# Attention scores and weighted values as four 64 by 64 tiles of TensorE, with the outputs summed from two banks and VectorE's work put in another order

## The chip, the core and the metric

The kernel runs on one core of a Trainium2 chip. The metric is the time of one launch in microseconds (us), as a median over runs. Five engines work side by side, each through its own list of instructions in order: TensorE (PE in the rows; its weight loads are listed as PEld), VectorE (DVE), ScalarE (ACT), GpSimd (POOL) and SyncE (SP), which starts the transfers. They wait for each other by semaphores. TensorE writes into PSUM, eight banks of 512 float32 columns on 128 partitions; the other tensors live in SBUF.

## The reference, cut to what matters

A decoder layer over 32 batches of 256 rows of 256 channels: linear attention, cross attention, and a layer of eight experts with a router, each followed by a layer norm. The change is in the cross attention: 16 heads of 64 channels, 256 queries, and 256 + 77 = 333 keys (the side input, masked, and a grid, unmasked).

```python
k_new = concat([keys @ Wk.T + bk, key_grid @ Wgk.T + bgk])      # 333 keys
v_new = concat([values @ Wv.T + bv, key_grid @ Wgv.T + bgv])
att = einsum('bhqd,bhdk->bhqk', q, k_new) * scale               # scores
att = softmax(where(mask, -inf, att[..., :256]) ++ att[..., 256:])
out = einsum('bhqk,bhkd->bhqd', att, v_new)                     # product with the values
return out.reshape(b, 256, 1024) @ Wo.T + bo
```

## The kernel before

The program has three parts: `prepare` (weights split into a rounded part and a remainder, the grid's keys and values into DRAM), `attention_and_router`, and `experts`. The middle part is the long one, and all of the change is in it. It goes over the batches in periods: period p computes the cross attention of batch p, the linear attention of batch p + 1 ("front") and the router of batch p - 1 ("route"). A period has eight steps j = 0 to 7, one for each pair of heads, so there are 256 steps in all. I call the tiles m = 0 to 3 of a step: m = 2t + i is query half t of head i of the pair.

What TensorE does in step j, in this order (function `period` under `block.tensor`):

- `scores(p, j)`: four products, one for each m. A head has 64 channels, so its operands fill only 64 of the 128 rows of the array. Head 0 uses the upper half of the rows and head 1 the lower, each with 128 columns. Each m writes a bank of its own, `score[m]`.
- `weighted_values(p, j - 1)`: the product of the step before with the values. Its contraction runs over 333 keys in three blocks (128, 128, 77 rows), and its result has 64 columns for each head: two tiles of 128 rows by 64 columns, both written into the second half of the bank `proj`.
- `others(p, j)`: work of the front and the router, in the score banks that VectorE has emptied (`fill` waits for that, `clear` makes the next scores wait until the last reader of a bank is done).
- `transposes(p, j, m)` of the probabilities into the banks `prt[m % 2]`, with `queries(p, j + 1)` after m = 1, and `output(p, j - 1)` (with Wo, into the bank `o_proj`) and `keys(p, j + 2)` after m = 2.

A float32 product of TensorE shows as two matmul records and two weight loads, as the rows show; the records of two tiles that don't overlap in the array run side by side.

ScalarE takes the exponentials (L964), copies the transposed probabilities out of `prt` into `prob_t` (L971), copies queries and keys (L950, L945) and rounds the output of the weighted values from `proj` into `o_t_hi` (`round_output`, L977), between the exponentials of m = 2 and m = 3. VectorE adds the mask to the scores and takes their minimum (L1080), inverts the sums (L1086), multiplies the tiles m = 1 and m = 3 by them (`weigh`, L1091), and takes the remainder of the rounded output, `proj` minus `o_t_hi` (`output_rest`, L1096). Behind that come the router's pieces: `residual` in step 1, `attended` in step 2 (L1068, L1057, L1061, L1173), `tokens` in step 3, `choice` in 6, `top_weight` in 7. Then the inversion and the weighing of m = 3, and then the front's pieces: `key_features` in step 1, `query_features` in step 2 (L1102, L1103, ending with L1115, which makes `lin_kv`), `linear_out` in step 3 (ending with L1126). GpSimd weighs the tiles m = 0 and m = 2 (L1346), turns the mask into numbers (L1320) and adds biases (L1351). The order is written out by hand in the four `period` functions; each engine waits where an instruction's semaphore asks for it.

In `scores`, tile m of the step waits for the last reader of bank m: in step 3 that is `feature_ready` for m = 1 and 2 and `lin_kv_ready` for m = 3, in step 4 `lin_a_ready` for m = 1 and 2.

## Time and profile before

| what | value |
|---|---|
| median of 3 runs | 2576.64 us (2576.52 to 2577.27) |
| the profiled execution, its time | 2576.09 us |
| the profiled execution, its span | 2574.2 us |
| TensorE busy | 97% of the span |
| VectorE, ScalarE, GpSimd busy | 66%, 64%, 57% |

The span is the stretch from the first to the last instruction that the profiler saw; the execution's own time is 1.9 us longer. The median of the unprofiled runs lies 0.55 us above the profiled execution. The busy time of TensorE is the union of its matmul records, whose ends are modelled, so that 97% does not mean that the array computes at its peak: where the next matmul can only start late, the modelled tail of the one before covers most of the gap. What tells is the distance from one start to the next.

### The profile page before, as it was taken

How to read it: one execution, taken by the hardware profiler on the slowest of the kernel's cores; microseconds unless marked ns; L12 is line 12 of the kernel's file. 1: busy time of each engine (PE TensorE's matmuls, PEld its weight loads, DVE VectorE, ACT ScalarE, POOL GpSimd, SP SyncE). 2: the span in 40 equal slices, each digit the busy share in tenths (PEclk: the TensorE clock that was granted, in tenths of full speed). 3: DMA queues.
4: the chain of work that ended last, by engine and by line, in shares of the span. 5: the costliest groups of instructions: out<-in, count | busy, mean ns of one | idle time of the engine just before them, and what ended most of it. 6: DMA issues, size and time to landing. Idle time of an engine off the chain costs nothing. (4 is left out here: it accounts for less than half of the span.)

```text
span 2574.2 us, 65045 instructions
## 1 busy us (share of the span) xinstructions
PE 2488.4 (97%) x17808; PEld 1997.2 (78%) x17808; DVE 1698.3 (66%) x6293; ACT 1655.0 (64%) x4561; POOL 1468.7 (57%) x1446
## 2 busy tenths in 40 slices
PE   8979999999999999999999999999999999994998
PEld 6767777777877777778777777777878777773997
DVE  3336667676676766766666676677766767664775
ACT  3337666676666666666666666666666666663664
POOL 1225666666666666666666666666666666662122
PEclk9989999999999999999999999999999999997999
DMA  8624111111111111111111111111111111111342
GB/s 264 227 93 131 49 50 51 43 42 39 49 49 46 44 47 45 48 45 42 47 44 45 44 45 41 44 44 40 41 32 43 45 42 41 42 57 71 115 172 71
DMA packets 119967, 165.41 MB, mean 64 GB/s; under 512 B 55574, under 2 KB 69910, under 8 KB 117742
## 3 DMA queue, kind: packets, MB, share of 16 engines
q1 hardware_dynamic: 106350, 142.77, 18.6%
q0 software_dynamic: 6656, 11.93, 1.3%
q10 hardware_dynamic: 6912, 10.10, 1.1%
q8 instruction: 25, 0.41, 0.1%
q14 instruction: 24, 0.20, 0.0%
HBM read 115.83 MB, written 58.03 MB: 68 GB/s over the span
## 5 line engine op out<-in xcount | busy, mean ns | idle before, releaser
L1346 POOL TENSOR_SCALAR prob<-prob,inv_total 128x333 f32<-128x333 f32 x512 | 598.2, 1176 | 615.5 <-DVE inv_total L1086 615.5
L1080 DVE CUSTOM_DVE_ANT_0 masked<-score,mask_add 128x333 f32<-128x333 f32 x1024 | 476.1, 503 | 521.4 <-PE score L779 507.2
L964 ACT ACTIVATE prob<-masked,low 128x333 f32<-128x333 f32 x1024 | 576.4, 564 | 251.7 <-DVE low L1080 251.7
L971 ACT ACTIVATE prob_t<-prt 128x384 f32<-128x384 f32 x1024 | 474.3, 492 | 92.5 <-PE prt L803 89.9
L803 PE MATMUL prt<-consts,prob 128*128 128x128 f32 x3072 | 466.0, 274 | 6.5 <-POOL prob L1346 5.5
L817 PE MATMUL proj<-prob_t,v_s 128*64 128x256 f32 (+1 forms) x3072 | 388.6, 388 | 0.6 <-ACT prob_t L971 0.6
L803 PEld LDWEIGHTS prt<-consts,prob 128*128 128x128 f32 x3072 | 355.9, 141 | 27.6 <-issue 8.2
L779 PE MATMUL score<-k_s,q_s 64*128 64x333 f32 x2048 | 364.4, 468 | 0.0
L817 PEld LDWEIGHTS proj<-prob_t,v_s 128*64 128x64 f32 (+1 forms) x3072 | 198.0, 136 | 191.9 <-issue 117.2
L1320 POOL TENSOR_SCALAR mask_add<-mask_in 128x1024 bf16<-128x1024 uint8 x256 | 274.0, 1070 | 21.6
L1091 DVE TENSOR_SCALAR prob<-prob,inv_total 128x333 f32<-128x333 f32 x512 | 271.4, 530 | 18.2
L779 PEld LDWEIGHTS score<-k_s,q_s 64*128 64x128 f32 x2048 | 183.3, 186 | 88.5 <-issue 42.7
L945 ACT ACTIVATE k_s<-proj 128x256 f32<-128x256 f32 x256 | 98.5, 385 | 217.3 <-PE proj L714 217.3
L964 ACT ACTIVATION_READ_ACCUMULATOR prob<-masked,low 128x1 f32 x1024 | 192.2, 188 | 0.0
L1086 DVE RECIPROCAL inv_total<-total 128x1 f32<-128x1 f32 x1024 | 160.7, 157 | 14.5 <-ACT prob L964 0.4
L714 PE MATMUL o_proj<-wo_hi,o_t_hi 128*128 128x256 f32 x512 | 165.3, 323 | 0.9 <-DVE o_t_lo L1096 0.9
L714 PE MATMUL proj<-x_t_hi,wq_hi 128*128 128x256 f32 x512 | 165.3, 323 | 0.0
L714 PE MATMUL proj<-f_t_hi,wk_hi 128*128 128x256 f32 x512 | 144.5, 282 | 0.8 <-ACT q_s L950 0.8
L714 PE MATMUL proj<-x_t_lo,wq_hi 128*128 128x256 f32 x512 | 144.0, 281 | 0.0
L714 PE MATMUL proj<-x_t_hi,wq_lo 128*128 128x256 f32 x512 | 143.9, 281 | 0.0
L714 PE MATMUL proj<-f_t_lo,wk_hi 128*128 128x256 f32 x512 | 143.8, 281 | 0.0
L714 PE MATMUL proj<-f_t_hi,wk_lo 128*128 128x256 f32 x512 | 143.8, 281 | 0.0
(215 smaller groups left out, 5707.8 us busy)
## 6 DMA issues: line engine op xcount, KB each, us to landing
mask_in<-in_mask SPq DMA_DIRECT2D x128, 256.0 KB, 2.7
v_s<-gv_dram SPq DMA_DIRECT2D x64, 154.0 KB
k_s<-gk_dram SPq DMA_DIRECT2D x256, 38.5 KB, 1.8
gk_dram<-wi_first ACTq DMA_DIRECT2D x40, 231.0 KB, 4.1
slots_dram<-row SPq DMA_DIRECT2D x16, 514.0 KB, 6.7
slots_in<-slots_dram SPq DMA_DIRECT2D x8, 1028.0 KB, 5.6
gv_dram<-wo_first SPq DMA_DIRECT2D x16, 512.0 KB
x_t_in<-in_x_t SPq DMA_DIRECT2D x32, 256.0 KB, 2.6
```

What stands on the lines that cost most here:

```text
L714: mm = pe.matmul(out, x[:, k], y[:, k], start=first and at == 0, stop=last and at == n - 1, **how)
L779: pe.matmul(score[m][:, 0:NK], q_s[half(i), j % RING, t * P:t * P + P], k_s[half(i), j % RING, :], start=True, stop=True).then_inc(score_f ...
L803: mm = pe.transpose(prt[m % 2][:, k * P:k * P + P], prob[:, m, k * P:k * P + P], ident)
L817: mm = pe.matmul(proj[half(i), S:2 * S], v_s[0:rows, k, h * DK:h * DK + DK], prob_t[0:rows, i, k, :], start=(k == 0), stop=(k == 2))
L945: act.activation(k_s[:, j % RING, 0:S], proj[:, 0:S], ACT.Copy).then_inc(k_ready, 1)
L964: act.activation(prob[:, m, 0:NK], masked[:, m, :], ACT.Exp, bias=low[:, c:c + 1], scale=-1.0, accum_out=total[:, c:c + 1]).then_inc(prob_ ...
L971: act.activation(prob_t[:, i, :, t * P:t * P + P], prt[m % 2][:, 0:PW].rearrange("p (k q) -> p k q", k=3), ACT.Copy).then_inc(prob_t_ready, 1)
L1080: dve.tensor_tensor_reduce(masked[:, m, :], score[m][:, 0:NK], mask_add[:, c % (4 * RING), :], -SCALE, 3e38, ALU.add, ALU.min, low[:, c:c ...
L1086: dve.reciprocal(inv_total[:, c:c + 1], total[:, c:c + 1]).then_inc(inv_ready, 1)
L1091: dve.tensor_scalar(prob[:, m, 0:NK], prob[:, m, 0:NK], inv_total[:, c:c + 1], None, ALU.mult).then_inc(dve_weighted, 1)
L1320: pool.tensor_scalar(mask_add[:, slot:slot + 4, 0:S], mask_in[:, u % 2, half_at:half_at + 4, :], MASKED, 1.0, ALU.mult, ALU.mult).then_inc ...
L1346: pool.tensor_scalar(prob[:, m, 0:NK], prob[:, m, 0:NK], inv_total[:, c:c + 1], None, ALU.mult).then_inc(pool_weighted, 1)
```

## The change

The parts of the change:

1. `scores`: every product is cut into two of 64 by 64, one for each half of the 128 queries of the tile (c = 0, 1). The two heads and the two halves make four tiles of the array. Both tiles m of a query half are now waited for together, ahead of the group, and the semaphore is raised at c = 1.
2. `weighted_values`: the contraction blocks are cut into two halves of 64 rows (r = 0, 1). The upper half adds up in `proj`, the lower in `prt[1]`. The third block now has all 128 rows, of which 51 are zeros of `v_s`, set by a new memset of GpSimd ahead of everything; SyncE waits for it before its first load.
3. The two banks have to be added: ScalarE copies `prt[1]` into the new tile `o_part` (`copy_output`), VectorE adds it to `proj` into `o_sum` (`output_sum`), ScalarE rounds `o_sum`, now behind the exponential of m = 3 (`round_output`), and VectorE takes the remainder of `o_sum` (`output_rest`). The transposes of m = 1 wait for `o_copied`, since they write `prt[1]`; the queries wait for `o_summed`.
4. VectorE weighs m = 3 ahead of `output_rest` and of the router's pieces, no longer behind them.

```diff
@@ scores
-                        pe.matmul(score[m][:, 0:NK], q_s[half(i), j % RING, t * P:t * P + P],
-                                  k_s[half(i), j % RING, :], start=True, stop=True).then_inc(score_full, 1)
+                    stand(pe, pe_stood)
+                    for c in range(2):
+                        for i in range(2):
+                            mm = pe.matmul(score[2 * t + i][half(c), 0:NK],
+                                           q_s[half(i), j % RING, t * P + c * DK:t * P + c * DK + DK],
+                                           k_s[half(i), j % RING, :], start=True, stop=True)
+                            if c == 1:
+                                mm.then_inc(score_full, 1)
@@ queries
-                wait(pe, o_ready, PAIRS * b + j - 1)
+                wait(pe, o_summed, PAIRS * b + j - 1)
@@ transposes
+                if m == 1:
+                    wait(pe, o_copied, PAIRS * p + j)
@@ weighted_values
+                stand(pe, pe_stood)
                 for k in range(3):
-                    rows = KT_TILES[k]
                     for i in range(2):
                         h = 2 * j + i
-                        mm = pe.matmul(proj[half(i), S:2 * S], v_s[0:rows, k, h * DK:h * DK + DK],
-                                       prob_t[0:rows, i, k, :], start=(k == 0), stop=(k == 2))
+                        for r, ps in enumerate((proj[:, S:2 * S], prt[1][:, 0:S])):
+                            mm = pe.matmul(ps[half(i), :], v_s[half(r), k, h * DK:h * DK + DK],
+                                           prob_t[half(r), i, k, :], start=(k == 0), stop=(k == 2))
@@ ScalarE
+            def copy_output(b, j):
+                act.wait_ge(out_full, PAIRS * b + j + 1)
+                wait(act, o_summed, PAIRS * b + j)
+                act.activation(o_part[:, :], prt[1][:, 0:S], ACT.Copy).then_inc(o_copied, 1)
+
             def round_output(b, j):
-                act.wait_ge(out_full, PAIRS * b + j + 1)
-                act.activation(o_t[0][:, :], proj[:, S:2 * S], ACT.Copy).then_inc(o_rounded, 1)
+                act.wait_ge(o_summed, PAIRS * b + j + 1)
+                act.activation(o_t[0][:, :], o_sum[:, :], ACT.Copy).then_inc(o_rounded, 1)
@@ VectorE
+            def output_sum(b, j):
+                dve.wait_ge(o_copied, PAIRS * b + j + 1)
+                wait(dve, o_ready, PAIRS * b + j)
+                dve.tensor_tensor(o_sum[:, :], proj[:, S:2 * S], o_part[:, :], ALU.add).then_inc(o_summed, 1)
+
             def output_rest(b, j):
                 dve.wait_ge(o_rounded, PAIRS * b + j + 1)
-                dve.tensor_tensor(o_t[1][:, :], proj[:, S:2 * S], plain(o_t[0][:, :]), ALU.subtract
+                dve.tensor_tensor(o_t[1][:, :], o_sum[:, :], plain(o_t[0][:, :]), ALU.subtract
                                   ).then_inc(o_ready, 1)
@@ GpSimd, ahead of the periods
+            pool.memset(v_s[:, 2, :], 0.0)
             pool.memset(row[:, :, 0:2 * C + 1], 0.0)
```

What stands in a row on TensorE from the scores of step 3 to its first other work, before:

```order
L779 MATMUL score<-k_s,q_s 128x333 [waits q_ready,gk_loaded1,k_ready,masked_ready]
L738 REGISTER_ALU
L779 MATMUL score<-k_s,q_s 128x333 [waits feature_ready]
L738 REGISTER_ALU
L779 MATMUL score<-k_s,q_s 128x333 [waits feature_ready]
L779 MATMUL score<-k_s,q_s 128x333 [waits lin_kv_ready]
L812 REGISTER_ALU [waits prob_t_ready]
L817 MATMUL proj<-prob_t,v_s 64x256 [waits k_ready]
L817 MATMUL proj<-prob_t,v_s 64x256 x5
```

and of the changed kernel:

```order
L741 REGISTER_ALU [waits q_ready,gk_loaded1,k_ready,masked_ready]
L785 MATMUL score<-k_s,q_s 64x333 [waits feature_ready]
L785 MATMUL score<-k_s,q_s 64x333 x3
L741 REGISTER_ALU
L785 MATMUL score<-k_s,q_s 64x333 [waits feature_ready,lin_kv_ready]
L785 MATMUL score<-k_s,q_s 64x333 x3
L829 MATMUL proj<-prob_t,v_s 64x256 [waits k_ready]
L829 MATMUL prt<-prob_t,v_s 64x256
```

Twice as many products in each group (four rows become eight, and six become twelve, which alternate between `proj` and `prt`), and the wait for `lin_kv_ready` moves from the fourth score tile to the group of the third and fourth.

On VectorE, step 2, from the third inversion to the front's work, before:

```order
L1086 RECIPROCAL inv_total<-total 128x1 [waits prob_ready]
L1096 TENSOR_TENSOR o_t_lo<-proj,o_t_hi 128x256 [waits o_rounded]
L109 REGISTER_ALU [waits slots_zeroed,rows_free]
L1068 TENSOR_SCALAR row<-z,mv,rstd 128x256 [waits rstd_ready,scattered]
L1068 TENSOR_SCALAR row<-z,mv,rstd 128x256
...
L1174 TENSOR_SCALAR r_var<-r_mv 128x2
L1086 RECIPROCAL inv_total<-total 128x1 [waits prob_ready]
L1091 TENSOR_SCALAR prob<-prob,inv_total 128x333 [waits inv_ready]
L1101 REGISTER_ALU
L1102 TENSOR_SCALAR e_x<-e_x 128x256 [waits exp_ready]
```

and of the changed kernel:

```order
L1119 TENSOR_TENSOR o_sum<-proj,o_part 128x256 [waits o_ready,o_copied]
L1107 RECIPROCAL inv_total<-total 128x1 [waits prob_ready]
L1112 TENSOR_SCALAR prob<-prob,inv_total 128x333 [waits inv_ready]
L1123 TENSOR_TENSOR o_t_lo<-o_sum,o_t_hi 128x256 [waits o_rounded]
L109 REGISTER_ALU [waits slots_zeroed,rows_free]
L1089 TENSOR_SCALAR row<-z,mv,rstd 128x256 [waits rstd_ready,scattered]
...
L1201 TENSOR_SCALAR r_var<-r_mv 128x2
L1128 REGISTER_ALU
L1129 TENSOR_SCALAR e_x<-e_x 128x256 [waits exp_ready]
```

The sum is new, and the fourth tile's inversion and weighing stand ahead of the remainder and of the router's `attended` instead of behind it.

On ScalarE, step 6, before:

```order
L964 ACTIVATE prob,total<-masked,low 128x333 [waits prt_full,masked_ready]
L977 ACTIVATE o_t_hi<-proj 128x256 [waits out_full]
L962 REGISTER_ALU
L964 ACTIVATE prob,total<-masked,low 128x333 [waits prt_full,masked_ready]
L1010 ACTIVATE e_rel<-rel 128x16 [waits rel_ready]
...
L957 ACTIVATE v_s<-score 128x512 [waits out_full]
L971 ACTIVATE prob_t<-prt 128x3x128 [waits out_full,prt_full] x2
```

and of the changed kernel:

```order
L990 ACTIVATE o_part<-prt 128x256 [waits o_summed,out_full]
L974 REGISTER_ALU
L976 ACTIVATE prob,total<-masked,low 128x333 [waits prt_full,masked_ready]
L994 ACTIVATE o_t_hi<-o_sum 128x256 [waits o_summed]
L1027 ACTIVATE e_rel<-rel 128x16 [waits rel_ready]
...
L969 ACTIVATE v_s<-score 128x512 [waits out_full]
L983 ACTIVATE prob_t<-prt 128x3x128 [waits out_full,prt_full] x2
```

The rounding stands behind the last exponential and waits for VectorE's sum, and everything behind it on ScalarE waits with it.

## Rows read from the trace of the kernel before

**Rows 1.** The page: busy time and share of two engines; clock granted to TensorE.

```profile
PE 2488.4 (97%) x17808; PEld 1997.2 (78%) x17808; DVE 1698.3 (66%) x6293; ACT 1655.0 (64%) x4561; POOL 1468.7 (57%) x1446
...
PEclk9989999999999999999999999999999999997999
```

**Rows 2.** Timeline, TensorE in short windows of one step: start, us, operation, count.

```profile
1299.54 0.38 PE L803 MATMUL prt<-consts,prob 128*128 128x128 f32 x2
1299.85 0.55 PE L779 MATMUL score<-k_s,q_s 64*128 64x333 f32 x2
...
1300.51 0.73 PE L779 MATMUL score<-k_s,q_s 64*128 64x333 f32 x4
...
1300.79 0.45 PE L779 MATMUL score<-k_s,q_s 64*128 64x333 f32 x2
1301.17 0.44 PE L817 MATMUL proj<-prob_t,v_s 128*64 128x256 f32 x2
...
1301.44 0.14 PEld L817 LDWEIGHTS proj<-prob_t,v_s 128*64 128x64 f32 x1
```

**Rows 3.** Timeline, TensorE: the scores of step 3 and of step 4.

```profile
1351.19 1.67 PE L779 MATMUL score<-k_s,q_s 64*128 64x333 f32 x8
1352.79 1.52 PE L817 MATMUL proj<-prob_t,v_s 128*64 128x256 f32 x12
...
1358.79 1.39 PE L779 MATMUL score<-k_s,q_s 64*128 64x333 f32 x8
```

**Rows 4.** Timeline, VectorE in step 2 and into step 3.

```profile
1346.08 0.42 DVE L1096 TENSOR_TENSOR o_t_lo<-proj,o_t_hi 128x256 fp32r<-128x256 f32 x1
1346.42 1.12 DVE L1068 TENSOR_SCALAR row<-z,mv,rstd 128x256 f32<-128x256 f32 x2
...
1349.55 0.70 DVE L1091 TENSOR_SCALAR prob<-prob,inv_total 128x333 f32<-128x333 f32 x1
1350.17 0.28 DVE L1102 TENSOR_SCALAR e_x<-e_x 128x256 f32<-128x256 f32 x1
...
1351.48 0.49 DVE L1115 TENSOR_TENSOR lin_kv<-score,consts 128x136 f32<-128x136 f32 x2
```

**Rows 5.** Timeline, GpSimd in the same step 2.

```profile
1345.10 2.29 POOL L1346 TENSOR_SCALAR prob<-prob,inv_total 128x333 f32<-128x333 f32 x2 [3.40 <-DVE inv_total L1086]
1347.48 1.05 POOL L1320 TENSOR_SCALAR mask_add<-mask_in 128x1024 bf16<-128x1024 uint8 x1
1348.61 1.45 POOL L1351 TENSOR_TENSOR x_bias<-x,row_bias 128x256 f32<-128x256 f32 x2
```

**Rows 6.** Timeline, VectorE and GpSimd ahead of the first scores.

```profile
166.68 2.39 DVE L1068 TENSOR_SCALAR x<-z,l_mv,l_rstd 128x256 f32<-128x256 f32 x2 [0.91 <-POOL l_rstd L1295]
...
166.74 2.18 POOL L1320 TENSOR_SCALAR mask_add<-mask_in 128x1024 bf16<-128x1024 uint8 x2
```

**Rows 7.** Timeline, VectorE at the end of step 3 and the start of step 4.

```profile
1358.76 0.49 DVE L1126 TENSOR_TENSOR z<-score,lin_den 128x128 f32<-128x128 f32 x2
```

**Rows 8.** Timeline of step 6: VectorE, ScalarE, TensorE.

```profile
1380.65 0.40 DVE L1096 TENSOR_TENSOR o_t_lo<-proj,o_t_hi 128x256 fp32r<-128x256 f32 x1
1381.57 0.18 DVE L1198 TENSOR_TENSOR onehot<-consts,top_f 128x16 f32<-128x16 f32 x1
...
1379.47 0.36 ACT L977 ACTIVATE o_t_hi<-proj 128x256 fp32r<-128x256 f32 x1
...
1380.78 0.60 ACT L957 ACTIVATE v_s<-score 128x512 f32<-128x512 f32 x1 [0.29 <-PE score L714]
1381.46 0.87 ACT L971 ACTIVATE prob_t<-prt 128x384 f32<-128x384 f32 x2
...
1382.30 0.49 PE L803 MATMUL prt<-consts,prob 128*128 128x128 f32 x3
```

**Rows 9.** Timeline of step 7: VectorE's fourth mask, and TensorE's next work behind L817.

```profile
1387.41 0.08 DVE L1080 DVE_READ_ACCUMULATOR2_ANT low<- 128x1 f32 x1
...
1387.55 0.40 PE L900 MATMUL score<-onehot,consts 128*128 128x16 f32 x2 [0.24 <-DVE low L1080]
```

**Rows 10.** Timeline, GpSimd: the memset ahead of the periods.

```profile
145.20 0.95 POOL L1416 MEMSET row<- 128x1026 f32 x1 [27.16 <-POOLq L180]
```

More of the change, by code:

```diff
@@ L1023, in period @@
                     if j == 0 and route:
+                        copy_output(p - 1, PAIRS - 1)
+                    if j > 0 and attend:
+                        copy_output(p, j - 1)
+                    if attend:
+                        exponential(p, j, 3)
+                    if j == 0 and route:
                         round_output(p - 1, PAIRS - 1)
@@ L1026, in period @@
                         round_output(p, j - 1)
-                    if attend:
-                        exponential(p, j, 3)
                     others(p, j)
@@ L1241, in period @@
                     if j == 0 and route:
+                        output_sum(p - 1, PAIRS - 1)
+                    if j > 0 and attend:
+                        output_sum(p, j - 1)
+                    if attend:
+                        invert(p, j, 3)
+                        weigh(p, j, 3)
+                    if j == 0 and route:
                         output_rest(p - 1, PAIRS - 1)
```

12 lines of the change are left out of this document (6 added, 6 removed).

## The prediction, made before the changed kernel had run

> **What bounds the kernel now.** I read the page first: TensorE is busy for 97% of the span and its granted clock is full, 2.4 GHz, in the loop [rows 1]. VectorE, at 66%, can still set the end of single steps. The busy share hides what matters, so I went on to the timeline of TensorE and looked at distances from start to start. Within the scores two records start together, and the next two come 0.28 us later (1300.51, 1300.79), which is 333 columns at 2.4 GHz. In the product with the values it is 256/333 of that, 0.215. Against these steady distances three places in each step are late, all where the tile shape changes [rows 2]:
> - Transposes (128 by 128) to scores (64 by 128): the last of two transposes starts at about 1299.65, and with the 0.11 us between two of them its follower could start at 1299.76; the scores start at 1299.85, 0.09 late. Their second pair starts at 1300.51 - 0.28 = 1300.23, 0.38 after the first and not 0.28: the 128 columns of weights, loaded only after the change of shape, cost 0.10.
> - Scores to values (128 by 64): the last scores start at 1300.79, the follower could at 1301.07 and does at 1301.17: 0.10. Its second pair comes 0.27 later, not 0.215: 0.055 for 64 columns of weights, half of the 0.10 for 128.
> - Values to the 128 by 128 work: as large again, and the change leaves it alone.
>
> Then I read each step against the other engines: which waits of TensorE end late, and how close the others are. Two are there: step 3, where the scores take 1.67 us where step 4's take 1.39 [rows 3], since the fourth waits for `lin_kv`; and step 7, where TensorE stands 0.24 us or more for VectorE's fourth mask [rows 9].
>
> **What is taken from TensorE.** The work in the array stays: four tiles of 64 by 64 fill the same 128 by 128 as two of 64 by 128, so the scores keep 4 distances of 0.28 us and the product its 6 of 0.215 (the third block streams its 256 columns whether it has 77 rows or 128). What goes is the change of shape between them, with the weights exposed behind it, 0.10 + 0.055, and half of the exposed weights ahead of the scores, 0.05. That is **0.20 us a step**, if four tiles run side by side as two do now. This no row shows. For it: in [rows 2] two row tiles start together and two column tiles start together, at steady distances that the columns alone explain. I take no widening; a bound from the other side is below.
>
> The Trainium skill (TensorEngine Tiling (Array Packing), Key Properties) says that changing the tiling mode drains TensorE, while different tiles load and compute in parallel. The 0.09 and 0.10 us of [rows 2] agree with the first; for four tiles the trace has nothing.
>
> **What the others make of it, step by step.** In steps 0, 1, 2 and 5 TensorE's next waits have room for 0.2 us: the queries need the sum only about a microsecond after it is there. The new copy of ScalarE takes the place of the rounding (0.36 us, [rows 8]), the sum that of the remainder (0.42 us, [rows 4]), and the rounding and the remainder follow inside times in which both engines stood. 4 x 0.20 = 0.80 us a batch, of which step 2's share is counted with step 3.
>
> *Steps 2 and 3.* VectorE is nearly full here: it ends `lin_kv` at 1351.97, after step 3 has begun at 1351.19 [rows 3, 4]. Now the sum (0.42), the inversion and weighing of m = 3 (some 0.6 with its wait for the exponential) stand ahead: the first of the two L1068 starts at about 1347.4, not 1346.42. Right then GpSimd starts its mask (1347.48 in [rows 5], some 0.1 later behind a prolonged weighing). What that does stands in [rows 6]: two L1068 took 2.39 us beside two masks that took 2.18, where a pair takes 1.12 otherwise [rows 4], so a VectorE operation of this kind waits for GpSimd's mask. I let the first L1068 pass and the second wait for the mask's end, 1348.7 plus 0.15. The pair ends 1.3 us later than before. The statistics behind it are not held, and end at about 1350.1, where GpSimd's bias additions, ending at 1350.06 before and 1350.25 now, no longer hold much. In return the weighing of m = 3 (0.70 us there, held by those additions) is gone from its old place, so L1102 starts at 1350.3 to 1350.45 against 1350.17. `lin_kv` is ready at about 1352.15. Step 3 starts 0.20 earlier, at 1350.99; the second group of scores could run 0.61 later, at 1351.60, and waits till 1352.27; the product starts 0.56 later at 1352.83. Before, it started at 1352.79 and had its 0.055 of weights to load, so 1352.85. **Both steps together: 0.00.** All of step 2's gain is spent in step 3.
>
> *Step 4.* The same order in step 3 lets `tokens` meet the mask, and the last L1126, which ended at 1359.25 [rows 7], 0.2 before the third score needed it, ends some 0.15 later, while TensorE wants it earlier. I keep **0.10** of 0.20.
>
> *Step 6.* Here VectorE takes the norm of the front first and reaches the remainder only at 1380.65. Before, that held nobody; ScalarE had rounded at 1379.47 and gone on [rows 8]. Now ScalarE's rounding waits for the sum, which ends at 1381.02 (1380.65 - 0.05 + 0.42). Queued behind it: the router's exponential, v_s and the copies of the transposed probabilities. With 0.04 us for a semaphore and each instruction starting 0.1 before the one ahead of it ends: rounding (0.36) to 1381.42, the router's exponential (some 0.2) to 1381.53, v_s (0.60) from 1381.43 to 1382.03, the first copy (0.87 for an overlapping pair, so 0.5 alone) from 1381.93 to 1382.44. TensorE's third transposes need some 0.2 us more, for the semaphore and their weights: 1382.62. They would have started at 1382.30 - 0.20 = 1382.10. The stall is 0.52, so the step **loses 0.32**.
>
> *Step 7.* The fourth mask depends on the scores' end, which comes 0.04 sooner; the rest becomes wait [rows 9]. **0.04.**
>
> *Once.* The memset of 1024 columns costs what that of 1026 does, 0.95 us [rows 10], ahead of TensorE's first matmul of the periods. SyncE's wait delays first loads by some 2 us whose data the scores want 30 us later: nothing.
>
> **Sum.** Steps 0, 1, 5: 0.60; 2 and 3: 0.00; 4: 0.10; 6: -0.32; 7: 0.04; together 0.42 us a batch, 32 batches 13.4 us, less 0.95: 12.5 us. From the profiled execution's 2576.1 that gives 2563.6, and from the median, 0.55 above it, **2564**. Two thirds of the 51 us that TensorE is given (0.20 x 256) go to VectorE's and ScalarE's lateness.
>
> **Rivals.**
> 1. *The lock costs more; slower.* `output_rest` now reads two SBUF tensors instead of PSUM and SBUF. If it too waits for GpSimd's weighing, which ends at 1347.39 [rows 5] and some 0.15 later once the fourth weighing runs beside it, all that follows in steps 2 and 3 moves by another 0.3 to 0.4 us, twice: step 3 loses 0.35 more and step 4 another 0.35. Then a batch loses 0.28: +9 us, +1 once, **2587**. It decides from about 0.4 us of further lateness a batch. Against it: `onehot`, also two SBUF inputs, took 0.18 us beside GpSimd's weighing [rows 8], though it has 16 columns; for it, nothing that size is in the loop. The Trainium skill (SBUF — State Buffer, Who interferes with whom) says that a VectorE instruction with two SBUF inputs contends with a GpSimd instruction that reads SBUF; this rule speaks for this rival, and [rows 6] agree for the one-input form. Chance 0.20.
> 2. *Weights are not fetched ahead between scores and product* (more records queued, or the wait at 1300.5 for the last copy binds): 0.15 us less in steps 0, 1 and 5, in 3 and nearly in 4 (6 and 7 wait anyway): 0.70 a batch, which leaves -0.28, 2587. Chance 0.07.
> 3. *Four tiles widen each other or run two by two.* Ten distances a step: each 10 ns costs 26 us, and 5 ns eats the forecast's gain. 2580 to 2620, chance 0.10. Two by two, the ten distances double: 2.4 us x 256, over 3100; chance 0.03. For it: twice the records in each distance. Against: the two that run side by side in [rows 2] cost each other nothing.
> 4. *The stalls are smaller*: step 6's rounding or the second L1068 slip through. Half of them gone gives 2546, all but step 7's 2530. Chance 0.20.
> 5. The forecast, 2556 to 2572: 0.40.
>
> **The numbers.** A measurement of this kernel can tell about 0.2%, 5 us, from no change. Faster by more: the forecast but for its upper edge, and rival 4: 0.57. Within: 0.15, from the edges of the forecast and rivals 1 to 3. Slower: 0.28. The range goes from 2543 to 2592; outside are rival 3 beyond 2592 (0.08), and the far end of 4 (0.06).
>
> **What would show it.** After: the product's first records 0.28 us behind the last scores, second scores 0.33 after the first; L779's successor with distances of 0.28 in groups of four. Step lengths: 0.20 shorter in 0, 1, 2, 5; step 3 longer by 0.2; step 6 longer by 0.3 with a TensorE wait for ScalarE's copy; step 7 nearly as before. In step 2 the second L1068 held till the mask ends. The forecast is wrong if distances in groups of four exceed 0.285 and 0.22, if `output_rest` takes over 0.5 us, or if GpSimd's mask waits for VectorE instead.

## The result, and the profile after

The changed kernel takes **2631.29 us** (median of 4 runs, 2630.42 to 2633.15) beside 2576.58 of the kernel before in the same series: ratio 1.0214, 95% interval 1.0196 to 1.0231. It is 54.7 us slower, where 12.5 us less were predicted, and outside the range. The profiled execution has a span of 2628.6 us, against 2574.2.

From the page of the changed kernel, against [rows 1]: TensorE's busy time and share, the clock it was granted, and the two queues that fetch instructions (packets, MB, share).

```profile
PE 2470.9 (94%) x22928; PEld 1988.7 (76%) x22928; DVE 1791.9 (68%) x6549; ACT 1727.5 (66%) x4817; POOL 1476.5 (56%) x1447
...
PEclk9989999999999999999999999999999999997999
...
q14 instruction: 165, 1.35, 0.2%
q8 instruction: 29, 0.48, 0.1%
```

The same two rows for the kernel before:

```profile
q8 instruction: 25, 0.41, 0.1%
q14 instruction: 24, 0.20, 0.0%
```

TensorE is busy for 17.5 us less than before, and the clock is the same. It waits more. And q14 has 141 packets more. That row sits at 0.2% of the DMA engines' time and is easy to pass over; it names the cause.

**Step by step.** A period of the loop is one batch, eight steps. The length of a step is read on TensorE's timeline, from the first scores of one step to those of the next; the means below are of periods 3 to 28. "Placed" is experiment e5, the same code at another place in VectorE's program.

| step | before | changed | predicted | placed |
|---|---|---|---|---|
| 0 | 7.88 | 9.50 | -0.20 | 7.88 |
| 1 | 9.25 | 9.06 | -0.20 | 9.06 |
| 2 | 8.75 | 8.76 | with step 3: 0.00 | 8.76 |
| 3 | 7.60 | 7.60 | | 7.60 |
| 4 | 8.78 | 8.83 | -0.10 | 8.82 |
| 5 | 8.66 | 8.46 | -0.20 | 8.47 |
| 6 | 8.24 | 8.58 | +0.32 | 8.58 |
| 7 | 8.56 | 8.55 | -0.04 | 8.55 |
| period | 67.72 | 69.34 | -0.42 | 67.72 |

Nearly all of the loss is one number, step 0. It was not among the steps that the prediction worried about. The loop holds periods 2 to 30, so VectorE jumps back 28 times, not 31 times as the expectations count; periods 0, 1 and 31 are written out ahead of the loop and behind it.

**Step 0.** VectorE's timeline at the turn of a period, changed kernel (start, us, line, operation, idle before it in brackets):

```profile
1351.25 0.16 DVE L1247 TENSOR_TENSOR scatter_at<-slot_f,beyond 128x2 int32<-128x2 f32 x1
1354.90 0.51 DVE L1101 CUSTOM_DVE_ANT_0 masked<-score,mask_add 128x333 f32<-128x333 f32 x1 [3.49 <-issue]
```

and before:

```profile
1256.19 0.16 DVE L1220 TENSOR_TENSOR scatter_at<-slot_f,beyond 128x2 int32<-128x2 f32 x1
1258.61 0.51 DVE L1080 CUSTOM_DVE_ANT_0 masked<-score,mask_add 128x333 f32<-128x333 f32 x1 [2.26 <-PE score L779]
```

Before, the idle time ended with TensorE's score. Now it ends with "issue": nothing that the profile shows was waited for. The scores of this step had started at 1352.24, and before, the mask followed them by 1.02 us; here by 2.66, so it is 1.6 us late. The waits view has the sum of such times (total us, times, longest):

```profile
DVE masked L1101 <- issue: 84.2, 26, 3.9
```

The view of one line, here that of the loop itself, gives the engine's own queue (count, duration in ns, first and last start). Changed kernel:

```profile
L594 DVEq COMPARE_BRANCH  x1: 63/63/63, 1351.3 to 1351.3; - x1
...
L594 ACTq COMPARE_BRANCH  x1: 45/45/45, 1352.4 to 1352.4; - x1
...
L594 ACTq FUSED_REGOPS  x1: 50/50/50, 1352.7 to 1352.7; - x1
...
L594 DVEq FUSED_REGOPS  x1: 63/63/63, 1354.4 to 1354.4; - x1
```

Kernel before:

```profile
L590 DVEq COMPARE_BRANCH  x1: 56/56/56, 1256.3 to 1256.3; - x1
...
L590 DVEq FUSED_REGOPS  x1: 63/63/63, 1256.6 to 1256.6; - x1
```

From its branch at the loop's end to its next instruction VectorE takes 3.1 us (2.79 to 3.48 in 25 periods), before 0.28 in all of them. ScalarE's branch costs 0.24 in both kernels. In each period q14 moves five packets of 8192 bytes, the first 1.3 us behind VectorE's branch; before, it moves none from 355 us until the loop is over. VectorE fetches its loop anew.

**The terms that were predicted.** TensorE in step 1 of the changed kernel, in short windows, against [rows 2]:

```profile
1361.78 0.51 PE L785 MATMUL score<-k_s,q_s 64*64 64x333 f32 x4
1362.11 0.46 PE L785 MATMUL score<-k_s,q_s 64*64 64x333 f32 x4
...
1362.67 0.46 PE L785 MATMUL score<-k_s,q_s 64*64 64x333 f32 x4
1362.95 0.38 PE L829 MATMUL proj<-prob_t,v_s 64*64 64x256 f32 x1
```

Four tiles go side by side: 0.33 from the first group to the second (0.38 before), 0.28 for 333 columns as before, and the product follows the last scores by 0.28, without the 0.10 of the change of shape. Its groups start 0.216 apart. In steps 1 and 5, where TensorE is the bound, this gives 0.19 us a step of the predicted 0.20.

Steps 2 and 3, VectorE and GpSimd, against [rows 4, 5]:

```profile
1375.87 1.46 DVE L1089 TENSOR_SCALAR row<-z,mv,rstd 128x256 f32<-128x256 f32 x2
...
1378.71 0.28 DVE L1129 TENSOR_SCALAR e_x<-e_x 128x256 f32<-128x256 f32 x1
...
1380.03 0.50 DVE L1142 TENSOR_TENSOR lin_kv<-score,consts 128x136 f32<-128x136 f32 x2
```

```profile
1376.02 1.16 POOL L1351 TENSOR_SCALAR mask_add<-mask_in 128x1024 bf16<-128x1024 uint8 x1
```

The second of the two row instructions waits for the end of GpSimd's mask at 1377.18, as forecast, and what VectorE does behind it, `lin_q` and `lin_kv`, is that much later. TensorE's first group of scores of step 3 now waits for the first `lin_q` (its `feature_ready`), and the second group for `lin_kv`, against [rows 3]. The first `lin_q` before, and with the change:

```profile
1350.48 0.42 DVE L1103 SCALAR_TENSOR_TENSOR lin_q<-score,e_x 128x256 f32<-128x256 f32 x1
```

```profile
1379.03 0.42 DVE L1130 SCALAR_TENSOR_TENSOR lin_q<-score,e_x 128x256 f32<-128x256 f32 x1
```

and TensorE with the change:

```profile
1378.97 0.49 PE L814 MATMUL prt<-consts,prob 128*128 128x128 f32 x3
1379.60 0.79 PE L785 MATMUL score<-k_s,q_s 64*64 64x333 f32 x8
1380.62 0.79 PE L785 MATMUL score<-k_s,q_s 64*64 64x333 f32 x8 [0.23 <-DVE lin_kv L1142]
```

In the median of the periods, the last transpose of step 2 starts 0.17 us earlier in the step than before, but the scores follow it by 0.38 us instead of 0.20. So step 2 keeps its old length, 8.76, and step 3 has nothing to lose, 7.60.

Step 6, ScalarE, against [rows 8]:

```profile
1409.34 0.42 ACT L994 ACTIVATE o_t_hi<-o_sum 128x256 fp32r<-128x256 f32 x1 [0.70 <-DVE o_sum L1119]
...
1409.77 0.58 ACT L969 ACTIVATE v_s<-score 128x512 f32<-128x512 f32 x1
1410.25 0.86 ACT L983 ACTIVATE prob_t<-prt 128x384 f32<-128x384 f32 x2
```

The rounding stands 0.70 us for the sum, and the copies behind it come late: +0.34 for a forecast of +0.32. In step 7 TensorE stands 0.42 for the fourth mask, where [rows 9] have 0.24:

```profile
1416.14 0.40 PE L912 MATMUL score<-onehot,consts 128*128 128x16 f32 x2 [0.42 <-DVE low L1101]
```

### The profile page after: what moved, and what is told of

It is laid out like the page before. It is cut to its first block and busy times, and to the rows that moved or that the text cites. A ratio compares the mean times of both kernels' runs of the same rounds, so it can differ in the third digit from the quotient of the medians.

```text
span 2628.6 us, 77055 instructions
## 1 busy us (share of the span) xinstructions
PE 2470.9 (94%) x22928; PEld 1988.7 (76%) x22928; DVE 1791.9 (68%) x6549; ACT 1727.5 (66%) x4817; POOL 1476.5 (56%) x1447
## 5 line engine op out<-in xcount | busy, mean ns | idle before, releaser
L1377 POOL TENSOR_SCALAR prob<-prob,inv_total 128x333 f32<-128x333 f32 x512 | 607.6, 1195 | 640.3 <-DVE inv_total L1107 640.2
L829 PE MATMUL proj<-prob_t,v_s 64*64 64x256 f32 x3072 | 377.7, 376 | 0.7 <-ACT prob_t L983 0.7
L829 PE MATMUL prt<-prob_t,v_s 64*64 64x256 f32 x3072 | 376.0, 376 | 0.0
L785 PE MATMUL score<-k_s,q_s 64*64 64x333 f32 x4096 | 359.8, 455 | 12.5 <-DVE lin_kv L1142 7.0
L829 PEld LDWEIGHTS proj<-prob_t,v_s 64*64 64x64 f32 x3072 | 236.6, 133 | 118.0 <-issue 1.2
L785 PEld LDWEIGHTS score<-k_s,q_s 64*64 64x64 f32 x4096 | 128.1, 132 | 139.7 <-issue 89.7
L829 PEld LDWEIGHTS prt<-prob_t,v_s 64*64 64x64 f32 x3072 | 224.7, 133 | 0.0
L1112 DVE TENSOR_SCALAR prob<-prob,inv_total 128x333 f32<-128x333 f32 x512 | 212.2, 414 | 18.1
```

The costliest lines, as they stand in the source:

```text
L785: mm = pe.matmul(score[2 * t + i][half(c), 0:NK], q_s[half(i), j % RING, t * P + c * DK:t * P + c * DK + DK], k_s[half(i), j % RING, :], s ...
L829: mm = pe.matmul(ps[half(i), :], v_s[half(r), k, h * DK:h * DK + DK], prob_t[half(r), i, k, :], start=(k == 0), stop=(k == 2))
L1112: dve.tensor_scalar(prob[:, m, 0:NK], prob[:, m, 0:NK], inv_total[:, c:c + 1], None, ALU.mult).then_inc(dve_weighted, 1)
L1377: pool.tensor_scalar(prob[:, m, 0:NK], prob[:, m, 0:NK], inv_total[:, c:c + 1], None, ALU.mult).then_inc(pool_weighted, 1)
```

## Experiments

Theory F: VectorE has to fetch its loop again. The rivals are named in the expectations. The places given are numbers of instructions in VectorE's compiled program, from the loop's first to its branch; one turn of the loop shows 308 records on VectorE's trace before and 324 after. Each ratio is to the kernel before, on the same chip.

### e1: the loop of the kernel before made as long

```diff
                         invert(p, j, 2)
+                        stand(dve, dve_stood)
+                        stand(dve, dve_stood)
```

> The kernel before, with two increments of a semaphore that nobody waits for added to each of VectorE's eight steps, so that its loop is as long as the changed kernel's (324 instructions instead of 308), and nothing of TensorE's work changed. If VectorE has to fetch its instructions again after the branch at the loop's end (theory F): the time from VectorE's COMPARE_BRANCH to its next instruction goes from 0.28 us to about 3 us, step 0 is some 1.7 us longer in each of 31 periods, and the time is 2620 to 2635 us. If step 0 is late because of the new order of VectorE's work or the tiles (theory O): 16 more instructions of some 0.02 us, off the critical path, 2576 to 2580 us.

**2613.2 us**, 1.0149 (1.0132 to 1.0166). The branch costs 3.07 us, q14 moves five packets a period, step 0 is 8.83. Sixteen instructions that do nothing, in the old kernel, bring the stop: F holds. The size was off: +0.95 us in step 0, not 1.7. The stop is as long, but in this kernel step 7 grew as well (8.56 to 8.91), and how that and step 0 share the delay stays open.

### e2 and e3: the same loops at another place

```diff
+            for _ in range(60):
+                stand(dve, dve_stood)
             dve.memset(seen[:, :, :], 0.0).then_inc(dve_zeros, 1)
```

This is e2, the kernel before; e3 has 67 of them in the changed kernel.

> The kernel before with 60 increments of an idle semaphore ahead of VectorE's attention work, outside the loop: the loop is as long as before (308 instructions) and does the same, but lies 60 instructions further on in VectorE's program (its first instruction is number 587 and its last 894, instead of 527 and 834). If only the loop's length decides, 2576 to 2579 us, with 0.28 us after the branch. If the place decides (loop and buffer cut into blocks of 128 instructions, the size of one record of the instruction queue, 8192 bytes at 64 a piece, so that a loop that reaches into a fourth block does not stay), about 3 us after the branch and 2620 to 2635 us. Theory O: 2577.

**2699.2 us**, 1.049 (1.0473 to 1.0508). The loop is as long as before, and the kernel 4.9% slower. VectorE stops twice:

```profile
1312.60 0.16 DVE L1220 TENSOR_TENSOR scatter_at<-slot_f,beyond 128x2 int32<-128x2 f32 x1
1316.27 0.51 DVE L1080 CUSTOM_DVE_ANT_0 masked<-score,mask_add 128x333 f32<-128x333 f32 x1 [3.51 <-PE score L779]
...
1318.68 0.51 DVE L1080 CUSTOM_DVE_ANT_0 masked<-score,mask_add 128x333 f32<-128x333 f32 x1 [1.90 <-issue]
```

Between the two masks it sits 1.90 us, seven instructions behind the loop's start. This is the boundary of a block: instruction 587 is the loop's first, so a block begins at 595. That the place decides was expected; the price, 125 us, was not.

> The changed kernel with 67 increments of an idle semaphore ahead of VectorE's attention work, outside the loop, which stays 324 instructions long and now lies at 623 to 946 instead of 556 to 879. If the place in blocks of 128 decides, the loop lies in three blocks again, the branch costs 0.28 us, step 0 is about 7.7 us instead of 9.45, and the time is 2631 - 31 x 1.75 = 2577, less what step 0's own gain is: 2568 to 2578 us. If the length decides, 2631 us as the changed kernel. Theory O: 2631.

**2592.0 us**, 1.0066 (1.0049 to 1.0082): 39 us gained by 67 instructions that do nothing. The branch costs 0.29 and q14 has 26 packets in all:

```profile
q14 instruction: 26, 0.21, 0.0%
```

The period is 67.73 and step 0 is 7.89, so 14 us more than hoped are left: the 67 increments delayed the first scores by 5.5 us, step 0 does not get its 0.20, and the periods outside the loop are longer (see e5).

### e4: the changed kernel with a shorter loop

```diff
-                wait(dve, prob_ready, s - 3)
                 if m == 0:
                     dve.wait_ge(mask_ready, PAIRS * p + j + 1)
-                dve.wait_ge(score_full, s + 1)
-                stand(dve, dve_stood)
+                if m % 2 == 0:
+                    dve.wait_ge(score_full, s + 2)
+                    stand(dve, dve_stood)
```

> The changed kernel with VectorE's loop made 305 instructions long instead of 324: of its masks, the wait for the exponential of the step before is left out (the reciprocal ahead of it in the same queue has waited for it), and masks 1 and 3 no longer wait on their own, as masks 0 and 2 wait for the scores of both, which end some 7 ns apart. Nothing of the computation is left out. Theory F: 0.28 us after the branch and 2566 to 2578 us. Theory O: the order of the work is that of the changed kernel, so 2629 to 2631 us.

**2635.6 us**, 1.0235 (1.0218 to 1.0252): a miss of both theories. The branch costs 0.28, q14 is still, and yet a period takes 69.5. This time it is step 2 (10.09 for 8.76) and step 0 (8.21). In step 2 `o_t_lo` takes 1.29 us instead of 0.42. It does so in steps 1, 4, 5 and 7 as well, which are longer by 0.13 at most. This was rival 1 of the prediction, the lock: a VectorE instruction that waits for the end of the GpSimd instruction beside it. e9 tests it.

### e5: placed without the delay

```diff
+            for _ in range(67):
+                stand(dve, p_stood)
             dve.wait_ge(weights_loaded, 16 * (len(whole) + 1))
             dve.wait_ge(gv_full, n_bias + 1)
```

Behind these increments VectorE has 7.84 us to wait.

> The changed kernel with the same 67 idle increments, now in VectorE's work on the weights ahead of the attention (where it stands 7.8 us for TensorE), so that its loop again lies at 623 to 946. As the run with 67 increments at the attention's start: 0.29 us after the branch, a period of 67.73 us. If those increments themselves delayed the first scores by 5.5 us there (182.5 against 177.0), they should be hidden here: 2586 us. If fetching the further instructions once costs that, 2591 us.

**2587.5 us**, 1.0052 (1.0038 to 1.0066); first scores at 177.0. This is the changed kernel without the fetch: it is 12.3 us behind the kernel before, where the changed kernel is 54.7 behind, so 42.4 us are gone. (The loop alone gives back 28 x 1.62 = 45; periods 1 and 31 are 2 us longer here than in the changed kernel.) The loop is as long as before (67.72). The rest lies in the unrolled periods: period 0 takes 66.7 for 64.9, period 1 70.9 for 68.0, and in the last the steps 0 to 5 are 8.35 to 8.95 where they were 7.6 to 8.4. Step 3 of period 0, VectorE and GpSimd:

```profile
206.30 0.68 DVE L1114 TENSOR_SCALAR prob<-prob,inv_total 128x333 f32<-128x333 f32 x1
206.90 1.29 DVE L1125 TENSOR_TENSOR o_t_lo<-o_sum,o_t_hi 128x256 fp32r<-128x256 f32 x1
```

```profile
204.56 2.23 POOL L1379 TENSOR_SCALAR prob<-prob,inv_total 128x333 f32<-128x333 f32 x2 [3.57 <-DVE inv_total L1109]
206.88 1.05 POOL L1353 TENSOR_SCALAR mask_add<-mask_in 128x1024 bf16<-128x1024 uint8 x1
```

and step 3 of period 17, in the loop:

```profile
1361.13 0.40 DVE L1114 TENSOR_SCALAR prob<-prob,inv_total 128x333 f32<-128x333 f32 x1
1361.44 0.41 DVE L1125 TENSOR_TENSOR o_t_lo<-o_sum,o_t_hi 128x256 fp32r<-128x256 f32 x1
```

```profile
1361.92 1.17 POOL L1353 TENSOR_SCALAR mask_add<-mask_in 128x1024 bf16<-128x1024 uint8 x1
```

In the loop the weighing gets through and the remainder is done 0.07 us before the mask begins. In period 0 the weighing is held to 206.98, the mask starts at 206.88, and the remainder waits until it ends at 207.93. A tenth of a microsecond decides over 0.87.

### e6: the rounding behind the values

```diff
-                    if j > 0 and attend:
-                        round_output(p, j - 1)
                     others(p, j)
                     if attend:
                         copy_transposed(p, j, 0)
+                    if j > 0 and attend:
+                        round_output(p, j - 1)
```

The diff shows steps 4 and 6; in step 0 it is the round_output of the period before, and the other steps keep their order.

> The same with one change of order on ScalarE: in steps 0, 4 and 6, which have values (v_s) to copy, the rounding of the outputs stands behind the values and the first copy of transposed probabilities, not ahead of them. Theory S (in these steps ScalarE's queue is the bound, since the extra copy of o_part and the rounding, 0.36 and 0.41 us, stand ahead of v_s): step 0 goes from 7.90 to about 7.68, step 4 from 8.83 to 8.65 to 8.75, step 6 from 8.58 to 8.05 to 8.25; together 0.5 to 0.75 us a batch, 16 to 24 us less than without it, 2562 to 2572. Rival: the remainder on VectorE then comes too late for TensorE's projection of the outputs (at 5.97 us in step 0) and for the router's work in step 6, and the time stays within 5 us or rises.

**2619.1 us**, 1.0172 (1.0158 to 1.0186): the rival. Step 0 takes 8.57 and step 4 9.24; step 6 gains 0.06. TensorE's third transposes in step 0 did start 0.20 earlier, but the remainder came into GpSimd's mask:

```profile
1354.07 0.90 DVE L1129 TENSOR_TENSOR o_t_lo<-o_sum,o_t_hi 128x256 fp32r<-128x256 f32 x1 [0.82 <-ACT o_t_hi L996]
```

In step 4 the remainder is not held, but it starts 6.81 us into the step instead of 4.69, and TensorE's `o_proj` starts behind it, 7.30 instead of 6.92 us into the step.

### e7 and e8: one half of the change each

```diff
-                        pe.matmul(score[m][:, 0:NK], q_s[half(i), j % RING, t * P:t * P + P],
-                                  k_s[half(i), j % RING, :], start=True, stop=True).then_inc(score_full, 1)
+                    stand(pe, pe_stood)
+                    for c in range(2):
+                        for i in range(2):
+                            mm = pe.matmul(score[2 * t + i][half(c), 0:NK],
...
```

This is e7, on the kernel before. e8 is the same diff backwards, on the placed kernel.

> The kernel before with the scores alone as four 64 by 64 tiles (as in the change), the product as before. VectorE's loop keeps its 308 instructions and its place. By the prediction's steps the change of shape stays between scores and product (0.10 us and 0.055 for the weights) and only half of the exposed weights ahead of the scores goes, 0.05 us a step, in at most 5 of 8 steps: 2568 to 2577 us. If four tiles of scores widen each other: over 2577.

**2568.3 us**, 0.9973 (0.9963 to 0.9983): faster than before. Each step but 3 is 0.02 to 0.05 us shorter. This is the half of the exposed weights ahead of the scores (in step 1 the second group of scores follows the first by 0.33 us instead of 0.38), without any new work for the others.

> The changed kernel, placed as the first of this group, with the scores as before (two tiles of 64 by 128) and the product alone as four tiles, with all that it brings to ScalarE and VectorE. By the prediction the shape changes between scores and product again: 0.20 us more in steps 1, 2 and 5, where TensorE binds, little in steps 0, 4, 6 and 7, where others do; step 3 somewhat longer: 2603 to 2615 us against 2586 to 2591. If the scores' shape makes no difference, the same as the first of this group.

**2620.9 us**, 1.018 (1.0165 to 1.0196), above what was expected. Steps 1 and 5 lose 0.20 each, as expected. Most of the rest is step 3, 8.34 for 7.60, which has another cause than the shape, the hold again:

```profile
1377.21 1.29 DVE L1119 TENSOR_TENSOR o_t_lo<-o_sum,o_t_hi 128x256 fp32r<-128x256 f32 x1
```

### e9 and e10: a small mask on GpSimd

```diff
-                pool.tensor_scalar(mask_add[:, slot:slot + 4, 0:S], mask_in[:, u % 2, half_at:half_at + 4, :], MASKED,
+                pool.tensor_scalar(mask_add[:, slot:slot + 4, 0:32], mask_in[:, u % 2, half_at:half_at + 4, 0:32], MASKED,
```

> The changed kernel with the shortened loop (305 instructions at 509 to 813), in which step 2 takes 10.04 us instead of 8.76, and in which GpSimd's making of the masks now covers 32 of 256 columns of each tile (the others stay 0, so the result is another). Theory L (the remainder o_t_lo, 1.29 us there against 0.42, and the weighing, 0.71 against 0.40, are held by GpSimd's mask_add and weighing): with the mask some 0.2 us instead of 1.05, o_t_lo can be held 0.3 at most, step 2 is 8.76 to 8.9, and the time 2635 - 31 x 1.2 - 5 = 2590 to 2597. Rival (the waits that were left out, or the place of the loop, make step 2 longer): 2630 to 2636, step 2 at 10.

Both kernels of this section mask only 32 of 256 columns, so their results are others.

On e4: **2590.5 us**, 1.0054 (1.0037 to 1.0071), 45 us less. `o_t_lo` takes 0.54 us in step 2, not 1.29: it was held by the mask. But step 2 is 9.35, not 8.76, and the same cut gains 21 us without e4's shortened loop (e10), so only about half of what e4 lost to e5 is the hold behind the mask. The other half is still there: in step 2 the fourth weighing takes 0.70 us and the row instructions 0.83 each, where e10 has 0.40 and 0.41, and they lie beside GpSimd's weighing and bias additions. Leaving out the waits had moved VectorE's work against GpSimd's; that this is all of the other half is not shown.

> The changed kernel, placed (2587.5 us), with GpSimd's mask over 32 columns of each tile alone. By theory L only the first two periods, in which o_t_lo takes 1.29 us, get shorter: period 0 from 66.7 to 65, period 1 from 70.9 to 68, together 5 us: 2582 to 2584. If something else makes them long (instructions met for the first time): 2587. If GpSimd's mask holds VectorE in the loop too: well below 2582.

On e5: **2566.3 us**, 0.9965 (0.9951 to 0.9979), 21 us less, where 4 to 5 were expected. Periods 0 and 1 are 2.2 and 2.1 us shorter and the last 3.7, which makes 8; nearly all the rest is 0.44 a period in the loop, in steps 2, 3 and 4. Steps 2 and 3 gain 0.32 together, and step 2 is 8.57: its 0.20 comes back once `lin_q` is in time. The prediction had let the hold of the second row instruction cost these two steps their 0.40; the size agrees, though the mask can hold other instructions as well.

### e11: the values' copies on ScalarE cut

```diff
+                if n in (1, 3):
+                    cols = slice(512, 512 + 64)
-                act.activation(v_s[:, t, cols], score[k][:, :], ACT.Copy).then_inc(v_ready, 1)
+                act.activation(v_s[:, t, cols], score[k][:, 0:cols.stop - cols.start], ACT.Copy).then_inc(v_ready, 1)
```

> The changed kernel, placed, with ScalarE's copies of the values (v_s) in steps 0 and 4 cut from 512 to 64 columns (the rest of v_s stays 0, so the result is another; GpSimd's memset of v_s is longer by some 2 us once). Theory S (ScalarE's queue, with the extra copy and the rounding in it, ends last in steps 0 and 4): step 0 goes from 7.90 to 7.68, step 4 from 8.82 to 8.65 to 8.70, 0.35 to 0.4 a batch, 2574 to 2578 us with the 2 us once. Rival (VectorE or GpSimd ends last there, as in the rounding moved back): steps 0 and 4 stay, 2587 to 2590.

**2578.9 us**, 1.0011 (1.0001 to 1.0021). Step 0 goes from 7.88 to 7.61, below what was expected: there ScalarE was the bound. Step 4 gains 0.05 only, so ScalarE is not alone there; with the small mask (e10) it went to 8.69. The copies are cut, so the result is another. In step 0 of the placed kernel ScalarE has nothing free once the rounding, now behind the last exponential, stands right ahead of `v_s`. `v_s` starts 4.58 us behind the step's first scores, as in the kernel before (4.56), and 4.36 behind them in e6, where the rounding is out of its way. So the copies for TensorE start no earlier than in the kernel before:

```profile
1335.33 0.42 ACT L996 ACTIVATE o_t_hi<-o_sum 128x256 fp32r<-128x256 f32 x1
1335.65 0.58 ACT L971 ACTIVATE v_s<-score 128x512 f32<-128x512 f32 x1
1336.13 0.86 ACT L985 ACTIVATE prob_t<-prt 128x384 f32<-128x384 f32 x2
```

### e12: VectorE's order undone

```diff
-                    if attend:
-                        invert(p, j, 3)
-                        weigh(p, j, 3)
                     if j == 0 and route:
                         output_rest(p - 1, PAIRS - 1)
...
                             top_weight(p - 1, rlink)
+                    if attend:
+                        invert(p, j, 3)
+                        weigh(p, j, 3)
```

> The changed kernel, placed, with the order of VectorE's work undone: sum and remainder stand where the remainder stood, and the fourth tile's inversion and weighing again behind the router's work. By the prediction the new order cost step 2 and 3 nothing together but also spared nothing there; undone, the router's row (L1091, two instructions) starts some 0.3 us earlier, but VectorE's remainder waits for ScalarE's rounding (0.41) with nothing between. Theory P: steps 0, 1, 5 the same; step 2 or 3 within 0.1; 2580 to 2592. Theory L: the remainder then starts some 0.2 us earlier or later against GpSimd's mask, and where it is held until the mask's end, 0.9 us a step, up to 31 x 2 more: over 2610.

**2624.5 us**, 1.0188 (1.0171 to 1.0205): steps 2 and 3 are 0.39 and 0.79 longer (9.15, 8.39). This is near theory L in size, though not by its way: `o_t_lo` takes 0.43 there. The row instructions meet the mask as before, and the fourth weighing, now behind the router's work, is late for TensorE's last transposes. The new order is worth 37 us to the new product; the change needs it.

### e13 and e14: the mask in four instructions

```diff
-                pool.tensor_scalar(mask_add[:, slot:slot + 4, 0:S], mask_in[:, u % 2, half_at:half_at + 4, :], MASKED,
-                                   1.0, ALU.mult, ALU.mult).then_inc(mask_ready, 1)
+                for k in range(4):
+                    last = pool.tensor_scalar(mask_add[:, slot + k, 0:S], mask_in[:, u % 2, half_at + k, :], MASKED,
+                                              1.0, ALU.mult, ALU.mult)
+                last.then_inc(mask_ready, 1)
```

> The changed kernel, placed, with GpSimd's mask_add made by four instructions of one tile each (about 0.26 us each) and not by one of 1.05 us; nothing is left out. If a VectorE instruction is held until the end of the GpSimd instruction it meets, and can start between two of them (theory L1): o_t_lo takes 0.7 us at most instead of 1.29, the first two periods and the last get shorter by 2 us each and the loop by up to 0.4 a period: 2568 to 2580 us. If the hold lasts as long as GpSimd has work queued (L2): 2587 or, for the longer mask, somewhat more.

**2574.7 us**, 1.0002 (0.9993 to 1.0011): theory L1. Step 2 of period 1, where the remainder takes 1.29 us in e5, VectorE and GpSimd:

```profile
261.22 0.65 DVE L1125 TENSOR_TENSOR o_t_lo<-o_sum,o_t_hi 128x256 fp32r<-128x256 f32 x1
```

```profile
261.20 1.87 POOL L1354 TENSOR_SCALAR mask_add<-mask_in 128x256 bf16<-128x256 uint8 x4
```

VectorE is held for one GpSimd instruction, 0.23 us longer than free, and the other engine pays: four take 1.87, not 1.05.

> The kernel before with the scores as four tiles (2568.3 us) and with the mask in four instructions. By L1 the row instructions of steps 2 and 3 and the weighing behind them are held less: step 3's start waits less for lin_kv (the scores of step 3 take 1.67 us instead of 1.39), up to 0.3 us a period, 2558 to 2568. By L2, or if GpSimd's four instructions are slower in all: 2568 to 2575.

On e7: **2563.9 us**, 0.9958 (0.9944 to 0.9971). The intervals of e7 and e14 overlap, but the traces tell them apart: a period is 0.09 shorter, and step 2 of the last period goes from 8.42 to 7.71. The kernel before paid for the lock too, less. This is the fastest kernel of the study that computes everything, 11 us below the kernel before. It has no part of the new product.

### e15: which blocks

```diff
+            for _ in range(70):
+                stand(dve, p_stood)
             dve.wait_ge(weights_loaded, 16 * (len(whole) + 1))
...
+            for _ in range(40):
+                stand(dve, dve_stood)
             dve.memset(seen[:, :, :], 0.0).then_inc(dve_zeros, 1)
```

> The changed kernel with 110 idle increments ahead of its attention work (70 in the work on the weights, 40 at the attention's start), so that VectorE's loop lies at 666 to 989. From the second stop in the kernel before shifted by 60 (seven instructions behind the loop's start, at number 595) block boundaries lie at 595 and every 128 or every 256 instructions from there. If blocks of 128 count and a loop may touch three: it now touches four (595, 723, 851 and 979 are their starts), and the time is that of the changed kernel, 2625 to 2640 us, with about 3 us after the branch. If blocks of 256 count and a loop may touch two: it touches two (595 and 851), 0.29 us after the branch, 2587 to 2593.

**2655.5 us**, 1.0311 (1.0294 to 1.0328), 3.49 us at the branch. Blocks of 128 instructions, and three of them; a packet of 8192 bytes is then 64 bytes an instruction. All places with block starts at 467, 595, 723, 851 and 979:

| kernel | loop at | blocks | branch, us |
|---|---|---|---|
| before | 527 to 834 | 3 | 0.28 |
| e4 | 509 to 813 | 3 | 0.28 |
| e3, e5 | 623 to 946 | 3 | 0.29 |
| changed | 556 to 879 | 4 | 3.07 |
| e1 | 559 to 882 | 4 | 3.07 |
| e2 | 587 to 894 | 4 | 3.03 |
| e15 | 666 to 989 | 4 | 3.49 |

The change moved the loop's end across 851: 29 instructions in the periods unrolled ahead of it and 16 in the loop. The kernel before had 16 to spare, where 45 were needed.

The Trainium skill (Runtime: NRT & Kernel Launch, Instruction fetch mechanics) says that an engine holds a few hundred instructions, streams the next ones in order, and has to wait for a fetch when a taken branch leads out of what it holds. The traces agree: 3.07 us at the branch. That section counts in blocks of 256 instructions and two of them, which e15 rules out for VectorE here: its loop touches two such blocks and stops all the same. q8, whose packets grow when TensorE's program alone does (25 before, 26 in e7), has 29 with the change, and none while the loop runs, with or without it.

## Why the prediction was wrong, step by step

**The step that failed is the one that was not there.** The prediction counted what the new instructions cost on their engines and never asked where VectorE's program lies. Step 0 stands in its sum among "Steps 0, 1, 5: 0.60" as 0.20 gained, and step 0 lost 1.62: VectorE waits 3.1 us at its branch for the loop's instructions. By e5 beside the changed kernel this is 42.4 us; e1, e2, e3 and e15 show the mechanism from both sides. Without it, e5 is at 2587.5, inside the range but 12 us slower where 12.5 faster were forecast; that this is also the number of rival 1 is luck, since its loss was put into steps 3 and 4 of every period, which do not have it.

**What TensorE is given: 0.20 a step.** Right: 0.19 in steps 1 and 5, and the distances are the forecast ones. Rivals 2 and 3 (weights not fetched ahead, tiles that widen each other) are out.

**Steps 0 and 4.** "In steps 0, 1, 2 and 5 TensorE's next waits have room for 0.2 us" holds for 1 and 5 and fails for 0: ScalarE has the values to copy there, and the rounding now stands right ahead of them (e6, e11). Measured, placed: 0.00 for -0.20, and step 4 +0.04 for -0.10, part ScalarE and part GpSimd's mask. The prediction looked at ScalarE's queue in step 6 alone; together these two cost 0.34 a period, some 10 us in the loop.

**Steps 2 and 3: 0.00.** The sum is right and the hold of the second row instruction is as forecast, but the way to it is wrong in one step: "Step 3 starts 0.20 earlier, at 1350.99". The change makes the first group of scores wait for `feature_ready`, too; e10, where the mask is short, has step 2 0.19 shorter. The first `lin_q` ended at 1350.90 before; by the prediction's own figures L1102 starts 0.13 to 0.28 later, so `lin_q` ends at 1351.03 to 1351.18, and step 3 could not start at 1350.99. Measured, step 2 keeps its length, and step 3 is not 0.20 longer. Both ways give 0.00, since in both the product starts behind `lin_kv`.

**Step 6: -0.32.** Right, -0.34. **Step 7: 0.04.** 0.01.

**Rival 1, the lock.** The mechanism was right and its size and its place were off. `o_t_lo` with two inputs in SBUF is held, 1.29 us for 0.42, where 0.3 to 0.4 was priced; but it is not the weighing that holds it, it is the mask behind. In the loop it slips through by 0.07 us; in the first two periods and the last it does not, some 8 us by e10 in the profiled executions. The weight against it, `onehot` with 0.18 us beside the weighing, was an instruction of 16 columns at another moment. The Trainium skill (SBUF — State Buffer, SBUF: two separate sides) says that, between a VectorE instruction with two SBUF inputs and a GpSimd instruction that reads SBUF, the one that starts first has the shared ports for its whole instruction. e13 agrees: with the mask in four pieces the hold shrank to 0.65 in all.

In the profiled executions: 43 us fetch; 9 in periods 0 to 2 and the last, nearly all the lock; 0 in the loop instead of -12; 2 at the two ends. That is 54 of 54.4.

## What to carry to other kernels

A loop that is close to what an engine keeps of its program has a price that no instruction shows: before adding a handful to it, count its instructions and look whether its engine's instruction queue is still while the loop runs, and afterwards look at the time from the branch to the next instruction. If it jumps, some idle instructions ahead of the loop, in a place where the engine waits anyway, are a cheap cure (here 67 of them for 42 us). Of a change with several parts, time the parts: here the scores alone, with a GpSimd instruction cut in four, gave 11 us, where the whole change lost 55.

## What the hardware showed that was not expected

- The same loop, 60 instructions further on: +125 us. The first stop is 3.0 us, and a block boundary right behind the loop's start adds a second of 1.9.
- Idle semaphore increments on VectorE cost 0.06 to 0.08 us each where nothing hides them (60 in e2 delayed the first scores by 3.8 us, 67 in e3 by 5.5), more than the 0.02 us that e1's expectation took for them.
- The hold between VectorE and GpSimd works both ways. Where VectorE's weighing gets through, GpSimd's is prolonged (2.45 us in step 2 of the changed kernel, 2.29 in [rows 5]), 0.16 us more than there. Its mask starts later by that, and the remainder passes by 0.07.
